# Normalising shared by ScalarE and VectorE, logits multiplied tile by tile, and a new written order of all steps

### Which function is being tuned?

```
x = x + 0.5 * ffn(layernorm(x))
x = x + attn(layernorm(x))
x = x + 0.5 * ffn(layernorm(x))

ffn(x):    logits = x @ gate_w + gate_b            # 8 experts
           two best experts per token, softmax over the two
           out = sum_e weight_e * (gelu(x @ w1[e] + b1[e]) @ w2[e] + b2[e])
           + shared: gelu(x @ ws1 + bs1) @ ws2 + bs2          # hidden size 512
attn(x):   h = layernorm(x) * g + b
           xc = silu(depthwise_conv3(h @ w1.T + b)); v = silu(h @ v1.T + b)
           ssm: h_t = A h_(t-1) + B xc_t, y_t = C h_t          # state of 64
           x = x + (y * v) @ w2.T + b
           x = x + gelu(layernorm(x) @ ff1.T + b) @ ff2.T + b  # hidden size 256
```

### What was edited?

The normalising steps NM and NR2 are divided: of the four blocks of a tile, ACT does two and DVE two (`BY_DVE`; NR stays with ACT). Each side counts its own semaphore, and all who read the tile wait for both. The logits step GT is cut into four of four matmuls (GT for the first tile, GU for the other three), each behind its own tile's copy. The order of units, the slots of CN, R2, LE, IM, IV, IW, the scan, the weights' powers, GL (from one slot ahead of CB to five) and CB are written anew.

```diff
+BY_DVE = {"NM": 2, "NR": 0, "NR2": 2}
 ...
-    parts = [("S", 0, 0, 0, 7, 0), ("S", 0, 1, 0, 1, 0), ("S", 0, 0, 7, 8, 0), ("S", 0, 1, 1, 3, 0),
-             ("R", 0, 0, 0, 4, 0), ("S", 0, 1, 3, 4, 0), ("R", 0, 0, 4, 23, 0), ("R", 0, 1, 0, 6, 0),
-             ("S", 0, 1, 4, 5, 0), ("R", 0, 1, 6, 8, 0), ("S", 0, 1, 5, 6, 0), ("R", 0, 1, 8, 11, 0),
-             ("S", 0, 1, 6, 7, 0), ("R", 0, 1, 11, 19, 0), ("S", 0, 1, 7, 8, 0), ("R", 0, 1, 19, 23, 0),
-             ("S", 1, 0, 0, 8, 12), ("R", 1, 0, 0, 2, 4), ("R", 1, 0, 2, 23, 2), ("R", 1, 1, 0, 2, 0),
-             ("S", 1, 1, 0, 1, 0), ("R", 1, 1, 2, 5, 0), ("S", 1, 1, 1, 2, 0), ("R", 1, 1, 5, 8, 0),
-             ("S", 1, 1, 2, 3, 0), ("R", 1, 1, 8, 10, 0), ("S", 1, 1, 3, 4, 0), ("R", 1, 1, 10, 11, 0),
-             ("S", 1, 1, 4, 5, 0), ("R", 1, 1, 11, 13, 0), ("S", 1, 1, 5, 6, 0), ("R", 1, 1, 13, 20, 0),
-             ("S", 1, 1, 6, 7, 0), ("R", 1, 1, 20, 23, 0), ("S", 1, 1, 7, 8, 0)]
+    parts = [("S", 0, 0, 0, 7, 0), ("S", 0, 1, 0, 3, 0), ("S", 0, 0, 7, 8, 0), ("R", 0, 0, 0, 7, 0),
+             ("S", 0, 1, 3, 4, 0), ("R", 0, 0, 7, 23, 0), ("R", 0, 1, 0, 6, 0), ("S", 0, 1, 4, 5, 0),
+             ("R", 0, 1, 6, 8, 0), ("S", 0, 1, 5, 6, 0), ("R", 0, 1, 8, 18, 0), ("S", 0, 1, 6, 7, 0),
+             ("R", 0, 1, 18, 19, 0), ("S", 0, 1, 7, 8, 0), ("R", 0, 1, 19, 23, 0), ("S", 1, 0, 0, 8, 12),
+             ("R", 1, 0, 0, 4, 4), ("R", 1, 0, 4, 23, 2), ("R", 1, 1, 0, 2, 0), ("S", 1, 1, 0, 1, 0),
+             ("R", 1, 1, 2, 3, 0), ("S", 1, 1, 1, 2, 0), ("R", 1, 1, 3, 8, 0), ("S", 1, 1, 2, 3, 0),
+             ("R", 1, 1, 8, 13, 0), ("S", 1, 1, 3, 4, 0), ("R", 1, 1, 13, 15, 0), ("S", 1, 1, 4, 6, 0),
+             ("R", 1, 1, 15, 23, 0), ("S", 1, 1, 6, 8, 0)]
 ...
-        put(at + 12, "GT", f, h)
+        for t in range(HALF_T):
+            put(at + 1 * t + 8, *(("GU", f, h, t) if t else ("GT", f, h)))
         put(at + 12, "R1", f, h)
-        put(at + 12, "TW", f, h)
-        put(at + 14, "CN", f, h)
-        put(at + 14, "R2", f, h)
+        put(at + 13, "TW", f, h)
+        put(at + 15, "CN", f, h)
+        put(at + 15, "R2", f, h)
         for n, name in enumerate(("LE", "IM", "IV", "IW")):
-            put({(0, 0): (-10, 5, 13, 17), (0, 1): (21, 25, 31, 34), (1, 0): (138, 145, 148, 154), (1, 1): (196, 191, 195, 195)}[f, h][n], name, f, h)
+            put({(0, 0): (-10, 5, 11, 15), (0, 1): (22, 26, 35, 36), (1, 0): (141, 145, 149, 155), (1, 1): (198, 193, 197, 197)}[f, h][n], name, f, h)
 ...
-            put(s - 1, "GL", 0, k)
+            put(s - 5, "GL", 0, k)
 ...
-    prepare(0, 0, -33)
+    prepare(0, 0, -34)
     prepare(0, 1, 5)
-    for b, s in enumerate([56, 58, 60]):
+    for b, s in enumerate([53, 55, 57]):
         put(s, "WT", b)
     for l in range(1, NSQ):
-        put(60 + 3 * l, "PW", l)
+        put(57 + 3 * l, "PW", l)
 ...
-    scan(1, 152)
+    scan(1, 153)
 ...
-    for t, s in enumerate([216, 218, 220, 223]):
-        put(s - 1, "GL", 1, t)
+    for t, s in enumerate([215, 221, 222, 227]):
+        put(s - 5, "GL", 1, t)
 ...
-                for s in range(SUB):
+                for s in range(SUB - BY_DVE[step]):          # ACT's share of NM, NR, NR2
 ...
+            def normalise(step, dst, src, k, which, done):      # DVE's share
+                for s in range(SUB - BY_DVE[step], SUB):
+                    i = SUB * k + s
+                    ins = TS(dst(s), src[:, i, :], rst[:, which, i:i + 1], nmr[:, which, i:i + 1], ALU.mult, ALU.add)
+                ins.then_inc(done, 1)
 ...
+            def logits(f, h, t):
+                emptied(pe, "PT", f, HALF_T * h + t, 0)
+                for s in range(SUB * t, SUB * (t + 1)):
+                    i = HALF_S * h + s
+                    ins = MM(bank("GT", f, h, 0)[:, s * E:(s + 1) * E], xfT[:, i * P:(i + 1) * P], gw[:],
+                             start=True, stop=True)
+                if t == HALF_T - 1:
+                    ins.then_inc(full("GT", f, h, 0), 1)
 ...
                 elif name == "GT":
                     f, h = key
-                    for t in range(HALF_T):
-                        emptied(pe, "PT", f, HALF_T * h + t, 0)
                     reserve(pe, "GT", f, h, 0)
-                    for s in range(HALF_S):
 ...
+                    logits(f, h, 0)
+                elif name == "GU":
+                    logits(*key)
```

More of the change, by code:

```diff
@@ L444, in macaron_kernel @@
         s_nr = sem("nrm_ready")
+        s_nmv = sem("half_normalised_by_vector")
+        s_nrv = sem("nrm_ready_by_vector")
+        s_nr2v = sem("nrm2_ready_by_vector")
         s_vv = sem("v_ready")
@@ L554, in store_normed @@
                 sp.wait_ge(s_nm, NB * f + k + 1)
+                if BY_DVE["NM"]:
+                    sp.wait_ge(s_nmv, NB * f + k + 1)
                 if f and (0, h) in ON_DEMAND:
@@ L665, in scatter @@
                     pool.wait_ge(s_nm, NB * f + HALF_T * (h + 1))
+                    if BY_DVE["NM"]:
+                        pool.wait_ge(s_nmv, NB * f + HALF_T * (h + 1))
                     pool.wait_ge(s_pos, 2 * f + h + 1)
@@ L697, in _ @@
                     pool.wait_ge(s_nr, k + 1)
+                    if BY_DVE["NR"]:
+                        pool.wait_ge(s_nrv, k + 1)
                     xs = x_tok[:, SUB * k:SUB * (k + 1), :]
@@ L736, in gelu @@
                         ins.then_inc(free("UP", u.m, c // 2), 1)
-            def normalise(dst, src, k, which, done):
-                for s in range(SUB):
+            def normalise(step, dst, src, k, which, done):
+                for s in range(SUB - BY_DVE[step]):
                     i = SUB * k + s
@@ L759, in _ @@
                     act.wait_ge(s_mom, MOMENTS[3 * f, k // HALF_T])
-                    normalise(lambda s: XN[:, SUB * k + s, :], x_tok, k, 0, s_nm)
+                    normalise("NM", lambda s: XN[:, SUB * k + s, :], x_tok, k, 0, s_nm)
                 elif name == "NR":
@@ L767, in _ @@
                         act.wait_ge(s_sc[k // HALF_T], 16 * 2 * HALF_S)
-                    normalise(lambda s: XN[:, SUB * k + s, :], x_tok, k, 1, s_nr)
+                    normalise("NR", lambda s: XN[:, SUB * k + s, :], x_tok, k, 1, s_nr)
                 elif name == "NR2":
@@ L773, in _ @@
                         filled(act, "T2", k - 2, 0)
-                    normalise(lambda s: nrm2[:, k % 2, s, :], XN, k, 0, s_nr2)
+                    normalise("NR2", lambda s: nrm2[:, k % 2, s, :], XN, k, 0, s_nr2)
                 elif name == "UE":
@@ L1076, in _ @@
                         moments(slice(HALF_S * at, HALF_S * (at + 1)), False)
+                elif name == "NM" and BY_DVE["NM"]:
+                    f, k = key
+                    dve.wait_ge(s_mom, MOMENTS[3 * f, k // HALF_T])
+                    normalise("NM", lambda s: XN[:, SUB * k + s, :], x_tok, k, 0, s_nmv)
+                elif name == "NR" and BY_DVE["NR"]:
+                    k = key[0]
+                    dve.wait_ge(s_mom, MOMENTS[1, k // MOM_T])
+                    if (0, k // HALF_T) in ON_DEMAND:
+                        dve.wait_ge(s_xn[k // HALF_T], 16 * HALF_T)
+                    else:
+                        dve.wait_ge(s_sc[k // HALF_T], 16 * 2 * HALF_S)
+                    normalise("NR", lambda s: XN[:, SUB * k + s, :], x_tok, k, 1, s_nrv)
+                elif name == "NR2" and BY_DVE["NR2"]:
+                    k = key[0]
+                    dve.wait_ge(s_mom, MOMENTS[2, k // HALF_T])
+                    if k >= 2:
+                        filled(dve, "T2", k - 2, 0)
+                    normalise("NR2", lambda s: nrm2[:, k % 2, s, :], XN, k, 0, s_nr2v)
                 elif name == "R1":
@@ L1211, in _ @@
                     pe.wait_ge(s_nm, NB * f + k + 1)
+                    if BY_DVE["NM"]:
+                        pe.wait_ge(s_nmv, NB * f + k + 1)
                     turn("PT", key, lambda s: XN[:, SUB * k + s, :])
@@ L1271, in _ @@
                     pe.wait_ge(s_nr, k + 1)
+                    if BY_DVE["NR"]:
+                        pe.wait_ge(s_nrv, k + 1)
                     turn("T", key, lambda s: XN[:, SUB * k + s, :])
@@ L1319, in _ @@
                     pe.wait_ge(s_nr2, k + 1)
+                    if BY_DVE["NR2"]:
+                        pe.wait_ge(s_nr2v, k + 1)
                     turn("T2", key, lambda s: nrm2[:, k % 2, s, :])
```

### What did one profiled run look like?

How to read it: one execution, slowest core, us unless ns; L and a number is a source line. 1 busy time by engine, 2 the same in 40 slices (tenths; PEclk the granted TensorE clock), 3 DMA queues, 4 the chain that set the end, 5 groups by cost and what they waited for, 6 DMA issues and landing times.

```text
span 677.4 us, 12666 instructions
## 1 busy us (share of the span) xinstructions
PE 582.4 (86%) x3707; PEld 505.4 (75%) x3707; DVE 289.4 (43%) x938; ACT 328.2 (48%) x835; POOL 310.3 (46%) x331
## 2 busy tenths in 40 slices
PE   1596999959999899999859698999999699999980
PEld 0486989959998668867647475768789688899980
DVE  3385374001139642234567994244342921421115
ACT  3254454524656863307545453327664255545540
POOL 2147747777535422412101785114232277777740
PEclk9997899979999899969956798899997899999995
DMA  8961153434564112300040212323133133662416
GB/s 288 353 191 48 51 170 121 155 109 131 183 196 156 54 55 71 106 9 32 13 124 1 93 40 69 100 73 125 36 110 110 63 124 99 205 192 86 147 36 186
DMA packets 75329, 76.43 MB, mean 113 GB/s; under 512 B 9440, under 2 KB 56784, under 8 KB 75264
## 3 DMA queue, kind: packets, MB, share of 16 engines
q1 hardware_dynamic: 65592, 56.51, 25.9%
q0 software_dynamic: 9312, 19.09, 8.7%
q10 hardware_dynamic: 360, 0.03, 0.0%
HBM read 26.71 MB, written 24.77 MB: 76 GB/s over the span
## 4 chain that ended last, share of the span: by engine, by line
PE 51%; POOL 18%; DVE 12%; issue 8%; DMA 6%; ACT 3%; SPq 1%; DVEq 1%; ACTq 0%; POOLq 0%
PE Z L1191 18%; PE Z L1176 16%; POOL sorted_x_dram L673 15%; DVE x_tok L1048 3%; PE Z L1220 3%; DMA G<-token_y_dram 2%; PE Z L1335 2%; PE Z L1326 2%; PE Z L1158 2%; POOL token_y_dram L682 2%; ACT XN L741 2%; PE Z L1314 2%; PE Z L1297 2%; DMA token_y_dram<-yo,destI 2%; PE Z L1312 2%
## 5 line engine op out<-in xcount | busy, mean ns | idle before, releaser
L682 POOL DMA_INDIRECT token_y_dram<-yo,destI x156 | 151.7, 973 | 216.3 <-DVE yo L885 180.5
L1191 PEld LDWEIGHTS Z<-W,hf 128*128 128x128 f32 x1760 | 222.2, 200 | 26.9 <-issue 20.3
L1191 PE MATMUL Z<-W,hf 128*128 (+1 forms) x1760 | 228.8, 284 | 14.1 <-DVE yo L885 10.3
L733 ACT ACTIVATE hf<-Z,colv 128x256 f32<-128x256 f32 (+1 forms) x496 | 189.6, 449 | 73.8 <-PE Z L1176 69.8
L1176 PE MATMUL Z<-xb,w1r 128*128 128x256 f32 (+1 forms) x736 | 154.8, 354 | 0.3 <-ACT xb L717 0.3
L1176 PEld LDWEIGHTS Z<-xb,w1r 128*128 128x128 f32 x736 | 122.8, 196 | 12.1 <-issue 0.8
L673 POOL DMA_INDIRECT sorted_x_dram<-XN,posI x96 | 103.0, 1073 | 50.0 <-issue 31.6
L885 DVE TENSOR_TENSOR yo<-Z,b2bc 128x256 f32<-128x256 f32 (+1 forms) x92 | 35.0, 382 | 205.7 <-PE Z L1191 156.5
L717 ACT ACTIVATE xb<-Z 128x256 f32<-128x256 f32 (+1 forms) x92 | 32.1, 351 | 142.7 <-PE Z L1158 142.2
L1176 PE MATMUL Z<-xfT,W 128*128 128x256 f32 x256 | 69.6, 422 | 6.3 <-DVE x_tok L892 6.3
L1176 PEld LDWEIGHTS Z<-xfT,W 128*128 128x128 f32 x256 | 52.6, 215 | 14.7 <-issue 7.5
(11 more groups left out here) (178 smaller groups left out, 503.3 us busy)
## 6 DMA issues: line engine op xcount, KB each, us to landing
w1r<-W SPq DMA_DIRECT2D x92, 256.0 KB
G<-token_y_dram SPq DMA_DIRECT2D x32, 256.0 KB, 3.5
xin<-sorted_x_dram SPq DMA_DIRECT2D x48, 128.0 KB
sorted_x_dram<-gel SPq DMA_DIRECT2D x2, 2496.0 KB, 12.7
W<-in_L_ffn_w_dram SPq DMA_DIRECT2D x16, 256.0 KB, 5.9
token_y_dram<-yo,destI POOLq DMA_INDIRECT x156, 2.3
x_tok<-in_L_attn_x_dram SPq DMA_DIRECT2D x8, 256.0 KB, 5.7
out_dram<-x_tok SPq DMA_DIRECT2D x8, 256.0 KB, 2.9
```

The costliest lines, as they stand in the source:

```text
L682: pool.indirect_dma_start(yt_dram[u.h][:, :], bass.IndirectOffsetOnAxis(destI[:, u.h, u.block + s:u.block + s + 1], 0), yo[:, u.r % NY, s, ...
L733: ins = nc.scalar.activation(hf[:, u.m % NH, c, 0:u.w], bank("UP", u.m, c // 2)[:, o:o + u.w], ACT.Gelu, bias=bias)
L1191: ins = MM(bank("DN", u.m, 0)[:, s * P:(s + 1) * P], hf[:, u.m % NH, c, s * P:(s + 1) * P], W[:, e, 1, c * P:(c + 1) * P], start=c == 0, s ...
```

### How long did it take before?

| what | value |
|---|---|
| median of three runs | 680.14 us |
| the profiled execution | 679.18 us, span 677.4 us |
| PE busy (matmul) | 582.4 us, 86% |
| ACT busy | 328.2 us, 48% |
| POOL busy | 310.3 us, 46% |
| DVE busy | 289.4 us, 43% |
| mean granted TensorE clock | 0.917 |
| chain that ended last | PE 51%, POOL 18%, DVE 12%, issue 8%, DMA 6%, ACT 3% |

### Did it help?

New time over old: 0.9675, so faster.

The changed kernel takes 658.93 us (median of ten executions, 656.07 to 662.01), the kernel before beside it 681.03 us. The ratio is 0.9675, 95% interval 0.9643 to 0.9708, so about 22 us less. The forecast was 666 us; the range of 656 to 678 holds the time, the sum of 13.9 us is 8 short. The profiled execution took 657.44 us, its span 655.7.

A forecast was written before the change was run, and what follows sets the result against it. Bounds were taken as when each preparation ends, then TensorE's and POOL's full queues. Seven terms sum to 13.9 us: span 677.4 becomes 663.5, predicted time 666 us, forecast within 661 to 675, whole range 656 to 678.

The forecast's parts named there:

- all upper bounds together: The upper bounds of all seven terms summed: 19.1 us gained in the whole kernel, which gives 661 us.
- a better clock in the first OW stage: Rival, chance 0.16: three 4 us stretches at clock 0.50 there may keep 1.00, 6.0 us less, 660 us.
- Term 1: Prologue: logits follow each tile, so R1 and the first scatter start earlier; 3.3 us gained.
- Term 2: Part (0, 0): a store moved ahead of POOL's last four scatter descriptors shortens TensorE's 7.70 us wait; 1.2 us gained.
- Term 3: T2 of half 0: TensorE's 1.62 us wait for the tile shrinks; 1.2 us gained, between 0.8 and 1.6.
- Term 4: Between the mixtures: logits end earlier, so CN, R2 and the scatter of (1, 0) move; 2.2 us gained, at most 3.8.
- Term 5: T2 of half 1: its wait is covered by two blocks fewer on ACT; 0.8 us gained, at least 0.
- The first rival: Full queues of POOL and DVE's chain take the gain back, waits only move; about 674 us, chance 0.26.
- The clock in the second OW stage: Slow case, chance 0.08: a DN between CMM and OW lowers the clock there, 6 us; in full 688 us.
- Term 6: Part (1, 1): the chain R1, R2, IM and the gathers behind it start earlier; 3.0 us gained, bounds 0.6 and 5.5.
- term 7: Tail: the last routed DN comes one DN earlier and the last store no longer queues; 2.2 us gained, bounds 1.2 and 2.4.
- the share that does not arrive sooner: Rival, chance 0.08: TensorE waits for DVE's part of a tile as before for ACT; about 7 us gained, 673 us.

The follow-up runs named there:

- the second trace of the changed kernel: The changed kernel run again with nothing altered, as the measure for its variants; 658.86 us, ratio 0.9696 to the kernel before.
- two kernels: The changed kernel with IV and IW of part (1, 1) two slots earlier, and one slot earlier; 662.89 and 663.74 us, ratios 0.9762 and 0.9772.

### Why was the prediction right, and where it was not?

The forecast's mechanisms were at work, the range held, and the sign was as given. Six of the seven terms were mis-sized, and one had the wrong sign. That the range held is in part luck: 658.93 us lie below the 661 of all upper bounds together, and the room below that stood for a better clock in the first OW stage, where the clock after still was 0.50 from 282 to 290 us. Two terms were forecast too large and five too small, and these errors partly cancel.

**Term 1, 3.3 us; measured 6.35.** The step that failed is that R1, CN and R2 "stay as long as they are", 14.0 us. They took 12.94 (35.84 - 22.90). The 14.0 held 1.64 us in which an instruction of R1 stood behind POOL's b2bc; after the change b2bc costs one instruction of R2 0.59, so 1.05 net. The rest: the logits cut 3.8 as worked out, 1.1 more because 11.45 us of TensorE's work took 10.3 (12.58 to 22.87), and 0.42 because the normalising started earlier, at 11.64 us instead of 12.06 (in the traces of all kernels it starts between 11.54 and 12.40). That is 6.4. The charge of 0.5 for DVE beside POOL's descriptors was not needed: they took 0.95 and 0.96. The 1.6 us given as this term's lower bound follow from none of its numbers; 3.8 less the bound of 0.9 is 2.9. By the second scatter 0.76 us of the gain were lost again: POOL idles 7.88 us ahead of it, not 6.91, for the same UP, which the prediction had named as what could be late next.

By the rule weighed there (the Trainium skill, "SBUF — State Buffer", Who interferes with whom) the descriptors would have paid an estimated 1.9 us beside DVE's tensor_scalar; the trace does not agree. Whether DVE's instruction was in the mode that the rule speaks of, no run here shows. The same section of the Trainium skill says that a DVE instruction with two SBUF inputs contends with a GpSimd instruction that reads SBUF. With that the trace agrees, 2.33 us instead of 0.29 without the share, 1.93 in the kernel before, and there the rule spoke for the change, which brings R1 out of b2bc's way.

**Term 2, 1.2; measured 2.8.** The order is the cause: with the old order the wait of 7.7 us is back and this gain is gone. That it is the store moved ahead of the last four descriptors fits POOL's timeline (two stores at 135.79 and 137.06 us, then four descriptors; before, eight descriptors on end from 136.08), but no run moved that store alone. The step that failed is its size: the sum moved one wait by 1.2 us, but what was left was met by two DNs, with an X and an UP between them, and the two waits make 4.78 us, 2.9 less than before.

**Term 3, 1.2; measured 4.4.** The wait for the tile gave 0.8 as bounded. The other 3.6 us are nowhere in the sum: 2.3 ahead of OW, which come with the new order (the old order with share and pieces has none of them), 0.7 less busy time of TensorE from OW to T2, at a mean clock of 0.81 instead of 0.75, and 0.6 behind T2. The 0.7 belong to the execution: the second trace of the changed kernel has 0.76 and 27.06 us of busy time there, where the kernel before has 26.15, and the whole term is 2.7 by it.

**Term 4, 2.2; measured 4.6**, above its upper bound of 3.8. The shorter wait ahead of PT (6.36 to 5.60) was in the bound, as PT at 342.5. What the sum had wrong are two sizes: PT to the end of the logits took 10.4 us, not 11.45, as in term 1, and from there to CN, behind the two UPs, it took 4.8, not 5.65 with one UP at the lower clock and one at the upper. Together these make 2.0 us, on top of the 2.5 worked out for such UPs, of which 2.2 were taken.

**Term 5, 0.8; measured -3.4.** The wait of 0.80 us at T2 went, as forecast. The step that failed is that nothing else in this stretch would change. The first rival came true in one place: TensorE reached the first X of (1, 0) 20.2 us earlier than before (the DN ahead of it ends at 401.62, before at 421.81), but POOL's scatter, started by R2 and 17.35 us earlier, set that X. So TensorE waited 3.42 us and then ran at the lower clock. The gain of term 4 did arrive at X, as carried over (422.37 to 405.04); what ends the scatter was not asked. With PB moved the wait goes, and from X to OW it takes 22.0 us instead of 24.4. The clock in the second OW stage, 0.50 where it had been 1.00, took part too; that was named as what would go wrong, but its reason (a DN between CMM and OW) is refuted.

The sign itself rests on one pair of executions, as the same stretches (us) in two more traces show:

| stretch | before | before, b2bc moved | after | after, second trace |
|---|---|---|---|---|
| first PB of half 0 to last FF2 (term 3) | 125.2 | 125.2 | 120.8 | 122.5 |
| first scatter of (1, 0) to T2 of half 1 done (term 5) | 121.9 | 129.8 | 125.3 | 123.1 |

With b2bc moved the steps of the last row are those of the kernel before, and they took 7.9 us more. How much of the -3.4 us is the order and how much the clock of these two executions stays open.

**Term 6, 3.0; measured 2.1, and term 7, 2.2; measured 5.6.** Counted from the last FF2, R1 of (1, 1) came 0.3 us later than worked out, and R2 to IM took 7.98 us, not 7.4, since the second evacuation ahead of IM cost 1.2 us (0.42, and 0.76 of idle time ahead of it). The clock did not fall there. The two descriptors that pass POOL ahead of the gathers stood in term 6 as an upper bound of 2.5. They are worth 2.7, by two kernels, and show in the stretch of term 7, since POOL is full from the first gather to the last stores. The order of the units is worth 1.0 there. Of the 5.6 some 1.8 remain; with the whole old order the stretch is 6.4 us longer, so parts of it do not add, and how is not settled.

Of the rivals, the share that does not arrive sooner is out: no wait of TensorE after names DVE's share. Behind the pieces the share is worth 2.7 to 4 us by the ratios, near the 3 that 0.8 a tile made; without the pieces it is worth 10 (0.9880 to 0.9729).

### What carries over to other kernels?

Read every instruction on the path that is far longer than its twins (1.93 us beside 0.29): here it stood behind another engine's work, and the change that moved it past that gained more than it cut. Two cures for one chain need not add, and a place where an engine meets a transfer "and so the gain stays" needs the next question, what ends that transfer. Where a queue is full from its first entry to its last, an entry moved ahead of the first is worth its whole length.

### What did the runs show of the hardware that was not expected?

- POOL's 128x1024 addition (2.34 us) stops some DVE instructions until it ends: 2.33 us for a 128x128 tensor_tensor of 0.29, 2.88 for a 128x8 tensor_scalar of 0.17. Others it does not: in the kernel before a tensor_reduce from 28.56 us took its usual 0.28 beside it, after the change a scan from 28.48 us its usual 0.42.
- The other way round, POOL's descriptors beside the last four instructions of IM (DVE tensor_tensor, 128x1024, 1.15 us each) took 1.64 to 1.97 us instead of 0.96, in the first two scatters of the kernels before and after. DVE's tensor_scalar of 128x128 left them at 0.95 to 0.96.
- The granted clock around the OW stage is not the same from one execution of the same steps to the next: 1.00 throughout, or down to 0.50 for part of it, which made 7.8 us between one pair of traces. Executions of the kernel before differ roughly along with their mean clock (a span of 675.5 us at 0.934, 681.4 at 0.914).
